# Twelve slots for the tiles of an expert kernel, and another order of its requests around the padding

## The chip, the cores and the metric

The kernel runs on one core of a Trainium2 chip. The metric is the time of one execution on the device in microseconds, as the median of several runs.

## What is computed

Sixteen sequences of 128 tokens with 128 features go through a conditioned LoRA projection, a gated linear attention with a residual, an expert chosen per sequence, and a mixture of eight experts with the two best of each token. The change touches the last part alone:

```python
router_logits = einsum('bth,eh->bte', x, router_w)
topk_values, topk_indices = top_k(router_logits, 2)
topk_weights = softmax(topk_values)
h1 = gelu(einsum('bth,efh->btef', x, w1) + b1)
expert_outputs = einsum('btef,ehf->bteh', h1, w2) + b2
mixed = sum(take(expert_outputs, topk_indices) * topk_weights)
```

2,048 tokens times two choices give 4,096 rows to compute. Rows of one expert are padded to whole tiles of 128, which gives at most 39 tiles.

## The kernel before, in words

The work comes in four groups of four sequences. A group runs through projections (TensorE), a scan over eight states (VectorE, L688), key-value products (GpSimd, L389), normalisation, the expert of the sequence, and the ranking of the tokens by expert (VectorE). Its token rows are then **scattered** by GpSimd (L411, eight indirect DMAs a group) into the table `routed` in DRAM, sorted by expert. A row carries 128 features, the place where its result belongs, and its weight.

Then come 39 **jobs**, one for each tile of 128 sorted rows. VectorE works out the lists of jobs (first row `jrow`, expert `jwex`; L808, L809) in three phases as the groups come in: jobs 0 to 8, 9 to 14, and 15 to 38 (`PHASES`, `EARLY = 15`). Only the third phase can meet rows that no token fills. For it, SyncE writes 128 padding rows behind each expert's last one (`pad_experts`, L244 to L248), and the jobs from 15 on wait until those writes and the last scatters have landed.

For job j, in turn:

- SyncE asks for the tile (`load_job`, L323, into `jin`) and for the first layer's weights, 256 KB (`load_weights`, L254, into `w1j`); for even jobs from 18 on ScalarE asks for the weights.
- TensorE transposes the tile (L1113), VectorE copies it to `jT` (L821) and the places to `jidx` (L824). TensorE applies the first layer (L1124), ScalarE the GELU (L541), TensorE the second layer (L1134) and its bias (L1136), VectorE scales the result into `res` (L830), and GpSimd **puts** it to its places in `mixed` (L420).

TensorE's order is: transpose of job j+1, first layer of job j, second layer of job j-2; this is called turn j here. Tiles, results and places have `SLOTS = 6` slots, and so have the weights. The request for tile j waits until the result of job j-6 is written. Jobs up to 17 are written out; on every engine most of the later ones run in a loop whose pass holds six jobs. The kernel's end loads the two results of every token, adds them and writes the output (L263, L948, L949, L366).

The order of SyncE's queue around the padding is written out by hand (L328 to L362).

Of the kernel before, what the change touches and what calls it, by code (L numbers as in the profile page):

```python
# [10 lines left out]
U32 = mybir.dt.uint32  # L11
# [4 lines left out]
P = 128  # L16
# [19 lines left out]
SLOTS = 2 * RING  # L36
# [15 lines left out]
assert JOBS % SLOTS == RING and EARLY % SLOTS == RING and EARLY + RING == 3 * SLOTS  # L52
# [7 lines left out]
def adaln_attn_ffn_kernel(nc, xT, x_rows, w_first, w_rest, w_spread, w_upgate, w_down, w_down_d, w_1, w_2, small, cond_row, cond_T,  # L60
# [6 lines left out]
    with ExitStack() as ctx:  # L67
# [3 lines left out]
        def sem(name):  # L71
# [97 lines left out]
        w1j = late[:, 0, 0:SLOTS * FF].rearrange("p (r f) -> p r f", r=SLOTS)  # L169
        y0 = late[:, 1, 0:NT].rearrange("p (g t) -> p g t", g=NG)  # L170
        y1 = late[:, 1, NT:2 * NT].rearrange("p (g t) -> p g t", g=NG)
        jT = x_sb[:, 0:RING * P].rearrange("p (r c) -> p r c", r=RING)
        actT = x_sb[:, RING * P:RING * (P + FF)].rearrange("p (r c) -> p r c", r=RING)
        jin = wdd[:, 0:SLOTS * ROW].rearrange("p (r c) -> p r c", r=SLOTS)
        res = wdd[:, SLOTS * ROW:SLOTS * (ROW + P)].rearrange("p (r c) -> p r c", r=SLOTS)
# [15 lines left out]
            pads_ready pe_jx pe_jh pe_jo jT_ready gelu_done added tanh_done up_gated""".split()  # L191
# [3 lines left out]
        s_put_idx = [sem(f"s_put_idx{r}") for r in range(SLOTS)]  # L195
        s_put_res = [sem(f"s_put_res{r}") for r in range(SLOTS)]
# [4 lines left out]
        s_w1j = [sem(f"s_w1j{r}") for r in range(SLOTS)]  # L201
# [22 lines left out]
        def up_bank(j, r):  # L224

            if isinstance(j, int) and j < EARLY:
                return (B_XVQ[1], B_HKA[1])[j % 2]
            return (B_HKA[1], B_XVQ[0], B_XVQ[1])[r]

        def down_place(j, r):  # L230

            if isinstance(j, int) and j < ONE_OUT:
                return B_XVQ[0][:, 0:P]
            return (B_Y, B_ROW[0], B_ROW[1])[r][:, 0:P]
# [15 lines left out]
        def load_weights(eng, j, r, used):  # L250
            e = eng.value_load(jwex[0:1, bass.ds(j, 1)], min_val=0, max_val=E - 1)  # L251
            if used is not None:
                eng.wait_ge(S["pe_jh"], used)
            eng.dma_start(w1j[:, r, :], w_1[bass.ds(e, 1), :, :].rearrange("e p f -> p (e f)")).then_inc(s_w1j[r], 16)  # L254
# [1039 lines left out]
```

## Time and profile before

| | us |
|---|---|
| median of 3 runs | 239.38 (239.27 to 239.49) |
| the profiled execution | 239.61 |
| its span in the profile | 237.3 |
| TensorE busy in the span | 186.3 (78%) |
| VectorE busy | 129.4 (55%) |
| GpSimd busy | 120.4 (51%) |
| ScalarE busy | 92.0 (39%) |

The profile is one execution. PE is TensorE, PEld its weight loads, DVE VectorE, ACT ScalarE, POOL GpSimd, SP SyncE; SPq is the queue in which SyncE issues DMAs. A matrix product of two float32 tiles shows as two matmuls a tile (x8 for the four tiles of a layer). Times in the trace count from the span's start. The names of tiles are those of the memory they lie in: `wdd` holds the job tiles and results, `x_sb` the transposed tiles and the GELU's output, `state` the weights and the loaded results, `w` the second layer's weights.

### The profile page before, as it was taken

The numbers are of one execution on the slowest core, as the hardware profiler recorded it, in microseconds if no ns is written. First come the engines' busy times: TensorE is split into PE (matmuls) and PEld (weight loads), VectorE is DVE, ScalarE is ACT, GpSimd is POOL, SyncE is SP. The second block draws the span as 40 slices with busy tenths as digits, with TensorE's granted clock in tenths as the row PEclk, the third lists the DMA queues.
The fourth block names the chain that finished last, engine by engine and source line by source line (L and its number), as shares of the span: only waits on it lengthen the run. The fifth ranks groups of instructions, "written<-read, shape, count | busy, mean of one in ns | idle before, by whom it ended". The sixth has DMA issues, their size and how long they took to land.

```text
span 237.3 us, 5527 instructions
## 1 busy us (share of the span) xinstructions
PE 186.3 (78%) x1322; PEld 149.5 (63%) x1323; DVE 129.4 (55%) x421; ACT 92.0 (39%) x262; POOL 120.4 (51%) x125
## 2 busy tenths in 40 slices
PE   0998889899699837986999997049999999999300
PEld 0242534496359526874899986049989898999200
DVE  0238993789999998894752873002233233322145
ACT  2343304532762243132743563004545445555000
POOL 5026489269667947730476177703444434444500
PEclk9999977999999985895899999758999999999855
DMA  5927399499929961164234263346755556461087
GB/s 145 381 81 216 118 271 336 138 267 330 388 107 262 307 220 58 48 207 133 74 112 114 68 159 101 101 131 198 205 166 171 152 148 220 142 194 33 20 295 235
DMA packets 28580, 41.84 MB, mean 176 GB/s; under 512 B 4195, under 2 KB 13928, under 8 KB 28169
## 3 DMA queue, kind: packets, MB, share of 16 engines
q1 hardware_dynamic: 23632, 33.29, 46.8%
q0 software_dynamic: 2336, 4.31, 5.6%
q10 hardware_dynamic: 2588, 3.96, 4.8%
q8 instruction: 10, 0.16, 0.3%
q14 instruction: 14, 0.11, 0.2%
HBM read 34.18 MB, written 7.82 MB: 177 GB/s over the span
## 4 chain that ended last, share of the span: by engine, by line
PE 45%; DMA 17%; DVE 14%; SPq 10%; issue 7%; POOL 3%; ACT 2%; ACTq 0%; POOLq 0%; DVEq 0%
PE bank L1124 10%; PE bank L1134 9%; DMA wdd<-routed 8%; PE bank L1010 7%; DVE state L688 3%; DMA state<-v_rows 3%; DMA state<-mixed 2%; PE bank L1113 2%; PE bank L1026 2%; DMA x_sb<-xT 2%; DVE prod L695 2%; SPq L251 2%; SPq L247 2%; POOL state L389 2%; SPq L254 2%
## 5 line engine op out<-in xcount | busy, mean ns | idle before, releaser
L541 ACT ACTIVATE x_sb<-bank,small_sb 128x128 f32<-128x128 f32 x156 | 44.7, 369 | 52.2 <-PE bank L1124 51.7
L420 POOL DMA_INDIRECT mixed<-wdd,jidx x39 | 37.9, 972 | 48.9 <-DVE wdd L830 43.3
L1124 PE MATMUL bank<-x_sb,state 128*128 128x128 f32 x312 | 44.0, 286 | 0.0
L389 POOL TENSOR_TENSOR state<-state,k_sb 128x512 f32<-128x512 f32 x29 | 35.9, 1271 | 15.5 <-DMA state<-v_rows 15.5
L1134 PE MATMUL bank<-w,x_sb 128*128 x312 | 43.1, 282 | 0.0
L1124 PEld LDWEIGHTS bank<-x_sb,state 128*128 128x128 f32 x312 | 40.0, 201 | 0.4
L830 DVE TENSOR_SCALAR wdd<-bank,wdd 128x128 f32<-128x128 f32 x39 | 13.7, 350 | 47.3 <-PE bank L1136 47.1
L1134 PEld LDWEIGHTS bank<-w,x_sb 128*128 128x128 f32 x312 | 38.7, 195 | 1.0 <-issue 0.6
L688 DVE TENSOR_TENSOR_SCAN state<-bank,state 128x512 f32<-128x512 f32 x32 | 38.6, 1215 | 0.2
L411 POOL DMA_INDIRECT routed<-rows,slot x32 | 31.6, 986 | 13.0 <-issue 9.6
L1113 PE MATMUL bank<-small_sb,wdd 128*128 128x128 f32 x39 | 12.0, 307 | 14.9 <-DMA wdd<-routed 13.8
L1010 PE MATMUL bank<-x1T,wug 128*128 128x128 f32 x128 | 20.2, 306 | 1.4 <-ACT x1T L499 1.3
L821 DVE COPY x_sb<-bank 128x128 f32<-128x128 f32 x39 | 11.2, 287 | 18.0 <-PE bank L1113 17.5
L695 DVE TENSOR_TENSOR prod<-state,bank 128x512 f32<-128x512 f32 x32 | 21.0, 669 | 0.0
L1010 PEld LDWEIGHTS bank<-x1T,wug 128*128 128x128 f32 x128 | 17.8, 214 | 3.2 <-issue 3.0
L1113 PEld LDWEIGHTS bank<-small_sb,wdd 128*128 128x128 f32 x39 | 5.7, 147 | 18.9 <-DMA wdd<-routed 11.7
L1026 PE MATMUL bank<-wd,hid 128*128 x64 | 14.2, 309 | 0.0
L994 PE MATMUL bank<-prod,small_sb 128*32 128x512 f32 x64 | 10.1, 701 | 2.4 <-DVE prod L695 2.4
L512 ACT ACTIVATE c_sb<-bank 128x128 f32<-128x128 f32 x16 | 4.4, 278 | 17.2 <-PE bank L1032 17.2
L961 PE MATMUL bank<-x_sb,wf 128*128 128x512 f32 x8 | 6.3, 876 | 6.0 <-DMA x_sb<-xT 6.0
L1026 PEld LDWEIGHTS bank<-wd,hid 128*128 128x128 f32 x64 | 9.8, 193 | 0.9 <-issue 0.8
L1028 PEld LDWEIGHTS bank<-wd,hid 128*128 128x128 f32 x64 | 9.7, 192 | 0.0
(151 smaller groups left out, 245.5 us busy)
## 6 DMA issues: line engine op xcount, KB each, us to landing
state<-v_rows SPq DMA_DIRECT2D x29, 256.0 KB, 5.2
state<-w SPq DMA_DIRECT2D x28, 256.0 KB, 2.8
wug<-w_upgate SPq DMA_DIRECT2D x16, 256.0 KB, 5.6
state<-w ACTq DMA_DIRECT2D x11, 256.0 KB, 3.0
wdd<-routed SPq DMA_DIRECT2D x39, 65.0 KB, 2.6
w<-w SPq DMA_DIRECT2D x1, 2048.0 KB, 9.5
wdd<-w_down_d SPq DMA_DIRECT2D x1, 1024.0 KB, 8.6
v_rows<-v_sb SPq DMA_DIRECT2D x4, 256.0 KB, 2.1
```

What stands on the lines that cost most here:

```text
L389: pool.tensor_tensor(state[:, g % 2, e, :], state[:, g % 2, e, :], k_sb[:, grp(g)], ALU.mult).then_inc(S["kv_ready"], 1)
L411: pool.indirect_dma_start(out=routed, out_offset=bass.IndirectOffsetOnAxis(ap=slot[:, g % 2, i, k:k + 1], axis=0), in_=rows[:, g % 2, i, k ...
L420: pool.indirect_dma_start(out=mixed, out_offset=bass.IndirectOffsetOnAxis(ap=jidx[:, r:r + 1], axis=0), in_=res[:, r, :], in_offset=None, ...
L541: last = act.activation(actT[:, r, c * P:(c + 1) * P], up_bank(j, r)[:, c * P:(c + 1) * P], ACT.Gelu, bias=b1[:, bass.ds(e * FC + c, 1)])
L688: dve.tensor_tensor_scan(st, hka(g)[:, :], st, 0.0, ALU.mult, ALU.add).then_inc(S["scanned"], 1)
L695: dve.tensor_tensor(prod[:, e, :], state[:, g % 2, e, :], xvq(g)[:, :], ALU.mult).then_inc(S["prod_ready"], 1)
L830: dve.tensor_scalar(res[:, slot_n, :], down_place(j, r), jin[:, slot_n, P + 1:ROW], None, ALU.mult).then_inc(s_put_res[slot_n], 1)
L1010: pe.matmul(bank[:, c * P:(c + 1) * P], wug[:, half * GB + n, c * P:(c + 1) * P], x1T[:, n * P:(n + 1) * P], start=(c == 0), stop=False, s ...
L1026: pe.matmul(bank[:, 0:P], hid[:, r, c * P:(c + 1) * P], w_of_c[:, 0:P], start=(c == 0), stop=False, skip_group_check=True)
L1113: pe.transpose(J_X[:, 0:P], jin[:, slot_n, 0:P], ident).then_inc(S["pe_jx"], 1)
L1124: last = pe.matmul(up_bank(j, r)[:, c * P:(c + 1) * P], w1j[:, slot_n, c * P:(c + 1) * P], jT[:, r, :], start=(c == 0), stop=(c == FC - 1) ...
L1134: pe.matmul(down_place(j, r), actT[:, r, c * P:(c + 1) * P], w2[:, bass.ds(e * (FC * P) + c * P, P)], start=(c == 0), stop=False)
```

## The change

It has five parts.

- Tiles, results and places get twelve slots, weights keep six (`SLOTS = 4 * RING`, `WEIGHTS = 2 * RING`). Job tiles move from `wdd` into `x_sb`, transposed tiles and GELU outputs from `x_sb` into `prod`; results stay in `wdd`. Counters for places and results, one for each slot before, become one each (`idx_ready`, `res_ready`).
- SyncE asks for four weights instead of six ahead of tile 0, for tiles 9 to 14 and for weights 9, 10, 11 and 13 ahead of the padding; ScalarE asks for the weights of all even jobs from 12 on.
- All loops over jobs and the one over the paddings are written out.
- GpSimd sends six instead of four of group 0's scatters ahead of group 3's key-value products.
- The eight scatters of group 3 go out in one go, without puts among them.

```diff
-SLOTS = 2 * RING
+SLOTS = 4 * RING
+WEIGHTS = 2 * RING
...
-        jT = x_sb[:, 0:RING * P].rearrange("p (r c) -> p r c", r=RING)
-        actT = x_sb[:, RING * P:RING * (P + FF)].rearrange("p (r c) -> p r c", r=RING)
-        jin = wdd[:, 0:SLOTS * ROW].rearrange("p (r c) -> p r c", r=SLOTS)
-        res = wdd[:, SLOTS * ROW:SLOTS * (ROW + P)].rearrange("p (r c) -> p r c", r=SLOTS)
+        jin = x_sb[:, 0:SLOTS * ROW].rearrange("p (r c) -> p r c", r=SLOTS)
+        res = wdd[:, 0:SLOTS * P].rearrange("p (r c) -> p r c", r=SLOTS)
+        job_sb = prod[:, :, :].rearrange("p e t -> p (e t)")
+        jT = job_sb[:, 0:RING * P].rearrange("p (r c) -> p r c", r=RING)
+        actT = job_sb[:, RING * P:RING * (P + FF)].rearrange("p (r c) -> p r c", r=RING)
...
         def pad_experts(eng):
             eng.wait_ge(S["pads_ready"], 1)
-            with eng.Fori(0, E) as e:
-                r = eng.value_load(padr[0:1, bass.ds(e, 1)], min_val=0, max_val=DUMMY - P)
+            for e in range(E):
+                r = eng.value_load(padr[0:1, e:e + 1], min_val=0, max_val=DUMMY - P)
                 eng.dma_start(routed[bass.ds(r, P), :], pad[:, :]).then_inc(S["s_padrow"], 16)
...
+        def act_loads(j):
+
+            return j >= ONE_OUT and j % 2 == 0
...
+            def load_job(j):
+                row = sp.value_load(jrow[0:1, j:j + 1], min_val=0, max_val=DUMMY + (E - 2) * P)
+                if j >= SLOTS:
+                    sp.wait_ge(S["res_ready"], j - SLOTS + 1)
+                sp.dma_start(jin[:, j % SLOTS, :], routed[bass.ds(row, P), :]).then_inc(s_job[j % SLOTS], 16)
...
-            for j in range(SLOTS):
-                weights_of(j)
+            for j in range(4):
+                load_weights(sp, j)
             sp.wait_ge(s_scatter[0], 16 * GB * TOPK)
             sp.wait_ge(s_scatter[1], 16 * GB * TOPK)
-            for j in range(SLOTS):
-                load_job(j, j, 0)
-            for j in range(SLOTS, PHASES[1][0]):
-                weights_of(j)
-                load_job(j, j % SLOTS, j // SLOTS)
+            for j in range(4):
+                load_job(j)
+            for j in range(4, PHASES[1][0]):
+                load_weights(sp, j)
+                load_job(j)
             sp.wait_ge(S["jobs_ready"], 2)
-            for j in range(PHASES[1][0], ONE_OUT):
-                weights_of(j)
-                if j == PHASES[1][0]:
-                    sp.wait_ge(s_scatter[0], 2 * (16 * GB * TOPK))
-                load_job(j, j % SLOTS, j // SLOTS)
+            sp.wait_ge(s_scatter[0], 2 * (16 * GB * TOPK))
+            for j in range(PHASES[1][0], EARLY):
+                load_job(j)
+                if not act_loads(j):
+                    load_weights(sp, j)
             pad_experts(sp)
-            for j in range(ONE_OUT, EARLY):
-                weights_of(j)
-                load_job(j, j % SLOTS, j // SLOTS)
             sp.wait_ge(S["jobs_ready"], 3)
...
+            sp.wait_ge(S["s_padrow"], 16 * (E + 1))
+            sp.wait_ge(s_scatter[1], 2 * (16 * GB * TOPK))
+            for j in range(EARLY, JOBS):
+                load_job(j)
+                if not act_loads(j):
+                    load_weights(sp, j)
...
-            scatter(0, range(0, 2))
+            scatter(0, range(0, 3))
             key_value(3)
             root(2)
-            scatter(0, range(2, GB))
+            scatter(0, range(3, GB))
             scatter(1, range(GB))
             root(3)
             scatter(2, range(GB))
             for j in range(4):
-                put(j, 1)
-            for i in range(GB):
-                scatter(3, range(i, i + 1))
-                put((4 + i) % SLOTS, (4 + i) // SLOTS + 1)
...
+                put(j)
+            scatter(3, range(GB))
+            for j in range(4, JOBS):
+                put(j)
...
-            with pe.Fori((EARLY + RING) // SLOTS, JOBS // SLOTS) as u:
-                for i in range(SLOTS):
-                    j, r = u * SLOTS + i, i % RING
-                    job_in(j + 1, (i + 1) % SLOTS, u + (i + 1) // SLOTS)
-                    job_up(j, r, i, u, j - 2)
-                    job_down(j - 2, (r - 2) % RING, (i + 1) % SLOTS, u if i < SLOTS - 1 else u + 1)
-            for j in range(JOBS - RING, JOBS + 2):
-                if j + 1 < JOBS:
-                    turn(j + 1)
-                if j < JOBS:
-                    up(j)
-                down_of(j - 2)
```

SyncE's queue around the padding, before: the request for tile 11 (L320, L323), then the loop over the paddings (L246 to L248, eight passes).

```order
L320 TENSOR_LOAD jrow
L320 ISA x2
L323 ISA [waits s_put_res5]
L323 DMA wdd<-routed 128x130
L246 UNCONDITIONAL_BRANCH [waits pads_ready]
L246 ISA
L247 TENSOR_LOAD padr
L247 ISA x2
L248 ISA
L248 DMA routed<-pad 128x130
L246 REGISTER_ALU
L246 COMPARE_AND_BRANCH
```

The same place with the change: the requests for weights 13 (L251) and tile 14 (L322, L325), then the first padding (L244, L245).

```order
L251 ISA [waits pe_jh]
L251 DMA state<-w 128x512
L322 TENSOR_LOAD jrow
L322 ISA x2
L325 ISA [waits res_ready]
L325 DMA x_sb<-routed 128x130
L244 TENSOR_LOAD padr [waits pads_ready]
L244 ISA x2
L245 ISA
L245 DMA routed<-pad 128x130
```

Tiles 12 to 14 moved ahead of the padding, and a padding has lost its register step and branch. Behind the last padding, with the change, stands the request for tile 15:

```order
L245 DMA routed<-pad 128x130
L322 TENSOR_LOAD jrow [waits s_scatter1,s_padrow,jobs_ready]
L322 ISA x2
L325 ISA [waits res_ready]
L325 DMA x_sb<-routed 128x130
```

It waits for the landing of the paddings and scatters with nothing between; before, the requests for weights and tiles 12 to 14 stood between.

GpSimd's queue with the change, from group 3's square root (L390, L392) on; L400 are scatters, L409 puts. Before, a put stood behind every second of the last eight scatters.

```order
L390 TENSOR_SCALAR var<-mv 128x4 [waits var_ready]
L392 TENSOR_TENSOR rstd<-var,minus_half 128x4 [waits var_eps]
L400 DMA routed<-rows,slot 18304x130 [waits rows_ready,slot_ready,brow_zero]
L400 DMA routed<-rows,slot 18304x130 x7
L409 DMA mixed<-wdd,jidx 4096x128 [waits res_ready,idx_ready] x4
L400 DMA routed<-rows,slot 18304x130 [waits rows_ready,slot_ready,brow_zero]
L400 DMA routed<-rows,slot 18304x130 x7
L409 DMA mixed<-wdd,jidx 4096x128 [waits res_ready,idx_ready] x35
```

The first eight scatters are group 2's, the second eight group 3's; the 39 puts are otherwise in their old order.

## Rows read from the trace of the kernel before

**Rows 1.** The page: busy tenths of TensorE in 40 equal slices of the span.
```profile
PE   0998889899699837986999997049999999999300
```

**Rows 2.** Waits: engine, line, releaser: us in total, times, longest us.
```profile
PE bank L1113 <- DMA wdd<-routed: 13.8, 7, 10.6
```

**Rows 3.** Timeline of TensorE around the long wait: start us, us, what [idle before].
```profile
146.74 0.22 PE L1136 MATMUL bank<-brow,ones 128*128 x1
157.54 0.47 PE L1113 MATMUL bank<-small_sb,wdd 128*128 128x128 f32 x1 [10.58 <-DMA wdd<-routed]
...
163.62 0.28 PE L1113 MATMUL bank<-small_sb,wdd 128*128 128x128 f32 x1
...
165.63 0.30 PE L1113 MATMUL bank<-small_sb,wdd 128*128 128x128 f32 x1
```

**Rows 4.** Timeline of SyncE's queue, 131 to 164 us.
```profile
133.14 0.34 SPq L254 DMA_DIRECT2D state<-w  x1
...
141.90 11.11 SPq L248 DMA_DIRECT2D routed<-pad  x8
...
155.30 0.36 SPq L323 DMA_DIRECT2D wdd<-routed  x1
...
162.37 0.34 SPq L323 DMA_DIRECT2D wdd<-routed  x1
```

**Rows 5.** Timelines of SyncE's queue, ScalarE and TensorE at the first jobs.
```profile
101.08 5.92 SPq L254 DMA_DIRECT2D state<-w  x6
107.83 2.90 SPq L323 DMA_DIRECT2D wdd<-routed  x3
...
108.44 0.60 ACT L495 ACTIVATE y_sb<-bank 128x512 f32<-128x512 f32 x1 [0.91 <-PE bank L994]
110.31 0.45 PE L1113 MATMUL bank<-small_sb,wdd 128*128 128x128 f32 x1 [1.93 <-DMA wdd<-routed]
```

**Rows 6.** Timeline of VectorE: the last instructions of the second and third list.
```profile
132.18 0.21 DVE L809 SCALAR_TENSOR_TENSOR jrow<-jst,first_row,jno 1x6 int32<-1x6 f32 x1
...
142.12 0.23 DVE L809 SCALAR_TENSOR_TENSOR jrow<-jst,first_row,jno 1x24 int32<-1x24 f32 x1
```

**Rows 7.** Timeline of GpSimd: products of group 3, square root, last scatter.
```profile
73.50 7.43 POOL L389 TENSOR_TENSOR state<-state,k_sb 128x512 f32<-128x512 f32 x6 [1.05 <-DMA state<-v_rows]
...
86.31 0.23 POOL L401 TENSOR_SCALAR var<-mv 128x4 f32<-128x4 f32 x1 [2.65 <-DVE mv L712]
...
150.60 0.97 POOL L411 DMA_INDIRECT routed<-rows,slot  x1 [0.30 <-issue]
```

**Rows 8.** The tile requests of line L323, all 39, from issue to landing.
```profile
DMA to landing us min/median/max: 1.8/2.6/4.0
```

**Rows 9.** Windows: us, busy PE, PEld, DVE, ACT, POOL, granted clock, DMA share, GB/s.
```profile
157.50:161.30 3.80, 3.76 (x18) 3.70 (x19) 0.35 (x2) 1.14 (x4) 0.00 (x0) 0.50 0.51 157
```

**Rows 10.** A tile in the chain that ended last; TensorE's transposes of jobs 25, 26, 27, 38.
```profile
183.60 3.93 DMA wdd<-routed
...
187.65 0.32 PE L1113 MATMUL bank<-small_sb,wdd 128*128 128x128 f32 x1 [0.19 <-DMA wdd<-routed]
...
190.09 0.28 PE L1113 MATMUL bank<-small_sb,wdd 128*128 128x128 f32 x1
...
192.05 0.28 PE L1113 MATMUL bank<-small_sb,wdd 128*128 128x128 f32 x1
...
215.39 0.28 PE L1113 MATMUL bank<-small_sb,wdd 128*128 128x128 f32 x1
```

**Rows 11.** Timeline of VectorE: one instruction, in group 1 and in group 2.
```profile
61.19 1.25 DVE L758 TENSOR_TENSOR oh<-small_sb,place_of 128x64 f32<-128x64 f32 x1
...
84.55 0.23 DVE L758 TENSOR_TENSOR oh<-small_sb,place_of 128x64 f32<-128x64 f32 x1
```

**Rows 12.** Timelines of GpSimd and SyncE's queue: the last put, the load of results.
```profile
223.22 0.97 POOL L420 DMA_INDIRECT mixed<-wdd,jidx  x1 [0.30 <-issue]
...
225.44 2.23 SPq L263 DMA_DIRECT2D state<-mixed  x5
```

More of the change, by code:

```diff
@@ L548, in early_gelu @@
                         act.wait_ge(S["jobs_ready"], phase + 1)
-                gelu(j, j % RING, j - 2 if j >= RING else None)
-            def next_weights(j, r):
-                load_weights(act, j + SLOTS, r, None)
+                e = act.value_load(jwex[0:1, j:j + 1], min_val=0, max_val=E - 1)
+                act.wait_ge(S["pe_jh"], j + 1)
+                if j >= RING:
+                    act.wait_ge(S["pe_jo"], j - RING + 1)
+                for c in range(FC):
+                    last = act.activation(actT[:, r, c * P:(c + 1) * P], up_bank(j)[:, c * P:(c + 1) * P], ACT.Gelu,
+                                          bias=b1[:, bass.ds(e * FC + c, 1)])
+                last.then_inc(S["gelu_done"], 1)
             act.wait_ge(S["s_wr"], 16)
@@ L1107, in _, with turn @@
             reduce_y(0, 0, True)
-            def job_in(j, slot_n, t):
-                pe.wait_ge(s_job[slot_n], t * 16 + 16)
-                if not (isinstance(j, int) and j == 0):
-                    pe.wait_ge(S["jT_ready"], j)
-                pe.transpose(J_X[:, 0:P], jin[:, slot_n, 0:P], ident).then_inc(S["pe_jx"], 1)
-            def expert_of(j):
-                return pe.value_load(jwex[0:1, bass.ds(j, 1)], min_val=0, max_val=E - 1)
-            def job_up(j, r, slot_n, t, before):
-                pe.wait_ge(s_w1j[slot_n], t * 16 + 16)
+            def turn(j):
+                for phase, (first, n) in enumerate(PHASES):
+                    if j == first:
+                        pe.wait_ge(S["jobs_ready"], phase + 1)
+                pe.wait_ge(s_job[j % SLOTS], 16 * (j // SLOTS) + 16)
+                if j:
+                    pe.wait_ge(S["jT_ready"], j)
+                pe.transpose(J_X[:, 0:P], jin[:, j % SLOTS, 0:P], ident).then_inc(S["pe_jx"], 1)
@@ L1120, in job_up, with up @@
+            def up(j):
+                pe.wait_ge(s_w1j[j % WEIGHTS], 16 * (j // WEIGHTS) + 16)
                 pe.wait_ge(S["jT_ready"], j + 1)
-                if before is not None:
-                    pe.wait_ge(S["gelu_done"], before)
+                if j == EARLY + 1:
+                    pe.wait_ge(S["res_ready"], ONE_OUT)
+                if j >= 2:
+                    pe.wait_ge(S["gelu_done"], j - 1 if j <= EARLY else j - 2)
                 for c in range(FC):
-                    last = pe.matmul(up_bank(j, r)[:, c * P:(c + 1) * P], w1j[:, slot_n, c * P:(c + 1) * P], jT[:, r, :],
+                    last = pe.matmul(up_bank(j)[:, c * P:(c + 1) * P], w1j[:, j % WEIGHTS, c * P:(c + 1) * P], jT[:, j % RING, :],
@@ L1154, in both @@
-            def both(j):
-                for phase, (first, n) in enumerate(PHASES):
-                    if j + 1 == first:
-                        pe.wait_ge(S["jobs_ready"], phase + 1)
-                turn(j + 1)
-                up(j)
+                if j:
+                    pe.wait_ge(S["res_ready"], j if j < ONE_OUT else j - RING + 1)
+                for c in range(FC):
+                    pe.matmul(down_place(j), actT[:, j % RING, c * P:(c + 1) * P],
+                              w2[:, bass.ds(e * (FC * P) + c * P, P)], start=(c == 0), stop=False)
@@ L1160, in both @@
+                pe.matmul(down_place(j), ones[:, :], brow[:, bass.ds(e * P + B2O, P)],
+                          start=False, stop=True).then_inc(S["pe_jo"], 1)
+            def both(j):
+                if j + 1 < JOBS:
+                    turn(j + 1)
+                if j < JOBS:
+                    up(j)
                 if j >= 2:
```

176 lines of the change are left out of this document (49 added, 127 removed).

## The prediction

> **What bounds the kernel now.** I began with the page's slices [rows 1]: TensorE is busy nine tenths nearly everywhere, except for a hole in slices 24 to 26, which is 142 to 160 us. The waits [rows 2] name it: TensorE waited 13.8 us in seven pieces for a job's tile, 10.6 us of them at once. The timeline of TensorE shows where: the last matmul of one turn at 146.74, then nothing until job 12's transpose at 157.54 [rows 3]. SyncE's queue shows why [rows 4]: from 141.90 to 153.0 it issues the eight paddings, 11.11 us, and job 12's tile is asked for behind them, at 155.30, though its list of jobs had been ready since 132.39 (the end of the instruction in [rows 6]). The padding guards only jobs 15 and up. So the bound there is not a transfer but the order of one queue.
>
> A second, smaller hole of the same kind: job 0's transpose waits 1.93 us for its tile, which SyncE asks for behind six weight loads [rows 5]. A third kind lies in the long run of jobs. A job costs 1.96 us when nothing is late (190.09 to 192.05 [rows 10]), but from job 15's transpose (165.63 [rows 3]) to job 38's (215.39 [rows 10]) 23 jobs took 49.76 us, 2.16 each. In the chain one such loss reads: the tile was asked for at 183.60, when a slot of six came free, took 3.93 us, and job 25's transpose started at 187.65, with its successor 2.44 us later [rows 10].
>
> **The change, step by step.** I follow two clocks, SyncE's and TensorE's, to job 15's transpose, the first that needs the padding in both kernels.
>
> *Start of the jobs.* Four weight loads instead of six precede tile 0. Six took 5.92 us, so one is (5.92-0.34)/5 = 1.12; tile 0 is asked for at 107.83-2.24 = 105.6 instead of 107.83 and lands near 108.0, taking the old 110.31-107.83 = 2.5 as the upper end. TensorE frees at about 108.4 (ScalarE's copy of y starts at 108.44) and can transpose y when that copy ends, at 109.04; now it does so a quarter of a microsecond behind job 0's transpose, which started at 110.31 [rows 5]. Gain **s = 1.5 us**, handed on because TensorE waits for nothing but short steps from there to 142. Ends: 0 (something else was due) and 3 (the matmuls behind the stall also run sooner at the full clock).
>
> *Two more scatters ahead of group 3's key-value products.* One takes 0.97 us with 0.30 idle ahead of it, so the two take 2.55 us of GpSimd; the products had waited 1.05 us for their load anyway, so they start 1.5 later, and the square root behind them had 2.65 us of idle time ahead of it [rows 7]. Cost nothing; the cover is that idle time, and if it were gone up to 1.5 us would fall on the residual.
>
> *Ahead of the padding.* The second list's ten requests (tiles 9 to 14, weights 9, 10, 11, 13) now stand before it; weights 12 and 14 are ScalarE's. The first goes out at 133.14 as before, 0.75 after the list [rows 4, 6]. Weights 13, the ninth, are due at 133.14+8x1.12 = 142.1 and wait for job 7's first layer, three turns before the one that ends at 146.96 [rows 3], so done by 140: no wait. Ten at 1.12 put the first padding at 144.3, later than now.
>
> *The padding written out.* Eight now take 11.11 us, (11.11-0.34)/7 = 1.54 each [rows 4]; they hold the same register load, check and issue as a tile request, plus the loop's own steps, so written out I take 1.12. The last goes out at 144.3+7x1.12 = 152.2. The new cost is naked: tile 15 stands right behind the wait for the padding to land, where six requests used to cover it. A write of this sort landed within 2.2 us (GpSimd's last put 223.22, first load of results 225.44 [rows 12]): 154.4. Then 0.75 to the request and 2.2 to land as tile 12 did (155.30 to 157.54): **job 15's transpose at 157.35-s = 155.9**, not 165.63.
>
> *Scatters in one go.* The last scatter of group 3 was issued at 150.60 [rows 7], with three puts among the eight; without them it goes out 3x1.27 = 3.8 us sooner, before s, so the padding stays the last to land. The puts behind wait up to 10 us, but with twelve slots VectorE first needs one of them back at job 16. Cost nothing.
>
> *TensorE meanwhile.* Jobs 12 to 14 run straight on: transposes at 146.8, 148.75, 150.7 and ready for job 15 at 152.7, all less s. It then idles 157.35-152.7 = 4.7 us instead of 10.6. After the old stall the granted clock was 0.50 [rows 9], the lower of its two levels (1.2 GHz), and the three jobs from 157.54 to 165.63 took 8.09 us instead of 5.88. I expect that price, 2.2 us, once more, behind job 15; both ends are 0 and 2.2.
>
> *From job 15 to 38.* A tile no longer waits for a slot; SyncE's only brake is the odd job's weights, free when a first layer six jobs back is done. It needs 1.5 requests a job, 1.7 us, under 1.96, and lands in 1.8 to 4.0 us [rows 8], against about 12 us of lead. So 23 x 1.98 = 45.5 instead of 49.76: **4.2 us**; ends 0 and 4.7.
>
> *Loops.* On TensorE, ScalarE and VectorE the written-out form takes away a register step and a branch per six jobs. The run of 1.96 lies inside a loop, so I give it nothing. The row in question is job 25, the head of a loop pass: 2.44 us [rows 10], but a late tile explains it. The Trainium skill ("Runtime: NRT & Kernel Launch", "Instruction fetch mechanics") says that a taken branch out of the fetched window stalls for a fetch, and that straight code is fetched ahead. By that rule three pass heads at about 0.5 us would be part of the 4.2 us and the sum would be the same.
>
> **Sum.** 165.63-155.9 = 9.8, less 2.2 for the clock, plus 4.2: 11.8 us. The tail behind job 38's transpose is untouched. The profiled execution took 239.61 around its span of 237.3, 0.2 above the median of 239.38: 239.38-11.8 = **227.6 us**.
>
> **Rivals.**
> *Full clock:* 4.7 us of idle time do not bring the lower clock; 225.4. Against it: 1.93 us of wait at job 0 already had slow matmuls around it. 8%.
> *The small stalls stay:* if the tiles' lateness came from crowded DMA engines, not from slots, the pace stays 2.16: 231.8. For it: landing of up to 4.0 us [rows 8]. Against: the request itself followed a slot's release. 13%.
> *The padding ends later:* the pitch stays 1.54, +3.4, or the landing is slow. In the old kernel it was hidden until about 161.6, 8.9 us after the last issue, so up to 6.7 more than I took. 231 to 234. 9%.
> *Slower, by straight code:* VectorE shows a 0.2 us instruction that took 1.25 [rows 11], a stall of 1.0 us that no wait explains, in straight code. If each of the 18 jobs that leave TensorE's loop met one on the path, +18: 245.6. It decides from 11.8/18 = 0.66 us a job. Against it: jobs 13 and 14 stand in straight code before as well, and from one transpose to the next, 163.62 to 165.63, they took 2.01 us [rows 3]. 3%.
> *The change does not do what it says:* tile 15 is held by something as late as now, a scatter or the third list. The list was ready at 142.35 [rows 6] and the scatters move forward. 1%.
>
> **Numbers.** My case has 66%. Its own range is 224.5 to 230.0, from s of 0 to 3, the clock's 2.2 and a pitch of 1.12 to 1.18 over 18 requests (the latter is (162.37-155.30)/6 [rows 4]). Taking in the small stalls and half of the late padding gives 224.0 to 232.5. The median repeats within 0.1 us, and about 0.2% (0.5 us) is what a measurement can tell from no change: faster 96%, same 1%, slower 3%.
>
> **What would show it.** Right: tile 12 asked for before the first padding; eight paddings in some 8.2 us; one wait of 4 to 5 us for a tile at job 15, near 156, and the lower clock after it; no wait for tiles behind; 23 jobs in 45 to 46.5 us; job 0's transpose near 108.4. Wrong: a wait of 8 us or more at job 15 (padding or landing mis-sized), or a pace of 2.1 with short waits for tiles (slots were not it), or with none (issue or fetch).

## The result, and the profile after

The changed kernel takes **226.88 us** (median of 4 runs, 225.80 to 230.02), the kernel before 239.32 us beside it (238.60 to 239.49, 4 runs): a ratio of 0.947, 95% interval 0.941 to 0.953. The profiled execution took 226.13 us around a span of 224.2, with a mean granted clock of 0.911; before it was 239.61 around 237.3.

The page, busy tenths in 40 slices:

```profile
PE   0897899899979943997899998953999999999100
...
PEclk9999976999999995599799999996799999999855
```

The hole of [rows 1] has shrunk to slices 26 and 27, counted from 0 as there, and behind it TensorE is at nine tenths until the jobs end. The waits (engine, line, releaser: us in total, times, longest) hold what is left of [rows 2]:

```profile
DVE wdd L798 <- PE bank L1094: 47.4, 37, 3.3
...
PE bank L1070 <- issue: 6.2, 1, 6.2
```

L1070 is the transpose of a job (L1113 before), L1094 the bias row that ends a turn. Seven waits of 13.8 us have become a single one; VectorE waits only for TensorE, which bounds the jobs. "Issue" says that the profile shows no releaser, and SyncE's queue names it (start us, us; L251 weights, L325 tiles, L245 paddings):

```profile
99.11 3.63 SPq L251 DMA_DIRECT2D state<-w  x4
103.57 3.63 SPq L325 DMA_DIRECT2D x_sb<-routed  x4
...
130.21 0.34 SPq L251 DMA_DIRECT2D state<-w  x1
...
139.62 0.34 SPq L325 DMA_DIRECT2D x_sb<-routed  x1
140.73 8.72 SPq L245 DMA_DIRECT2D routed<-pad  x8
152.78 0.36 SPq L325 DMA_DIRECT2D x_sb<-routed  x1
```

Tile 14 is asked for at 139.62, ahead of the first padding; eight paddings take 8.72 us (11.11 in [rows 4]); tile 15 goes out at 152.78, 3.67 us after the last of them (140.73+8.72-0.34 = 149.11). TensorE's timeline, as [rows 3] and [rows 10]:

```profile
106.14 0.48 PE L1070 MATMUL bank<-small_sb,x_sb 128*128 128x128 f32 x1
...
148.34 0.22 PE L1094 MATMUL bank<-brow,ones 128*128 x1
154.73 0.45 PE L1070 MATMUL bank<-small_sb,x_sb 128*128 128x128 f32 x1 [6.17 <-issue]
158.60 0.42 PE L1070 MATMUL bank<-small_sb,x_sb 128*128 128x128 f32 x1
161.36 0.28 PE L1070 MATMUL bank<-small_sb,x_sb 128*128 128x128 f32 x1
163.32 0.28 PE L1070 MATMUL bank<-small_sb,x_sb 128*128 128x128 f32 x1
...
202.50 0.28 PE L1070 MATMUL bank<-small_sb,x_sb 128*128 128x128 f32 x1
```

Job 0's transpose waits no longer for its tile (106.14; it waited 1.93 us in [rows 5]). The wait stands at job 15. Jobs 15 and 16 then take 3.87 and 2.76 us, and from job 17 (161.36) to job 38 (202.50) it is 1.96 us each, 21 times. Windows of the wait, of the turn behind it and of the steady stretch (us, busy PE, PEld, DVE, ACT, POOL, granted clock, DMA share, GB/s):

```profile
148.56:154.70 6.14, 0.00 (x0) 0.00 (x0) 0.35 (x1) 0.63 (x3) 4.13 (x5) 0.90 0.45 145
154.70:158.60 3.90, 3.87 (x18) 3.80 (x19) 0.35 (x2) 1.14 (x4) 0.00 (x0) 0.50 0.45 109
161.30:202.50 41.20, 41.20 (x381) 40.96 (x379) 12.78 (x63) 24.00 (x86) 19.96 (x21) 1.00 0.62 180
```

After the wait the clock is again at its lower level, as in [rows 9]; in the steady stretch it is full, and TensorE has no gap. GpSimd (the answer to [rows 7]):

```profile
72.33 9.86 POOL L378 TENSOR_TENSOR state<-state,k_sb 128x512 f32<-128x512 f32 x8
84.38 0.22 POOL L390 TENSOR_SCALAR var<-mv 128x4 f32<-128x4 f32 x1 [2.19 <-DVE mv L678]
```

Group 3's products start without a wait, and the square root still sits idle for 2.19 us ahead: the two scatters moved cost nothing.

**Where 13 us of span went.** I cut each span at three points that both kernels have: SyncE's first weight request, job 15's transpose, job 38's transpose.

| us | before | after | gain | forecast |
|---|---|---|---|---|
| start to first weight request | 101.08 | 99.11 | 2.0 | 0 |
| to job 15's transpose | 64.55 | 55.62 | 8.9 | 9.8 |
| to job 38's transpose | 49.76 | 47.77 | 2.0 | 4.2-2.2 = 2.0 |
| to the end of the span | 21.9 | 21.7 | 0.2 | 0 |

The middle rows are the change: 10.9 us, 11.1 with the tail, against 11.8 forecast, though one profile against one still holds about 1 us of chance either way (below). The first row is not. Nearly all the code ahead of that request is the same in every kernel of this study, and over 14 profiles the request fell anywhere from 99.11 (this one, the earliest) to 102.94 us; the gain of 2.0 is chance, and the runs hold more of it than 0.1 us. So below, profiles are compared from the first weight request on, and the medians only beside the kernel before on the same chip.

**The spread behind that request.** It goes with TensorE's clock. In the eleven profiles with four weights ahead of tile 0, job 3's transpose stands 12.8 us behind the first request where the granted clock from job 0 to 3 was 1.00 (three profiles), 13.7 to 14.0 us where it was 0.77 to 0.79 (four, the change among them), and 14.9 us where it was 0.66 to 0.71 (four). The code up to there is the same in all of them but for the number of slots, which no job before the seventh needs.

### The profile page after: what moved, and what is told of

It reads as the page before. It is cut to its first block, busy times and chain, and to the rows that moved or that the text cites. A ratio compares the mean times of both kernels' runs of the same rounds, so it can differ in the third digit from the quotient of the medians.

```text
span 224.2 us, 5334 instructions
## 1 busy us (share of the span) xinstructions
PE 181.6 (81%) x1322; PEld 148.7 (66%) x1322; DVE 126.5 (56%) x421; ACT 91.6 (41%) x261; POOL 120.1 (54%) x125
## 4 chain that ended last, share of the span: by engine, by line
PE 64%; DVE 10%; issue 8%; DMA 8%; POOL 5%; ACT 3%; SPq 0%; ACTq 0%; POOLq 0%
PE bank L1080 16%; PE bank L1092 15%; PE bank L964 6%; POOL state L378 3%; PE bank L948 3%; DMA state<-mixed 2%; PE bank L1070 2%; PE bank L980 2%; PE bank L915 2%; DMA state<-v_rows 2%; DMA x_sb<-xT 2%; DVE state L654 2%; PE bank L992 2%; POOL xr L385 2%; DVE prod L661 2%
## 5 line engine op out<-in xcount | busy, mean ns | idle before, releaser
L527 ACT ACTIVATE prod<-bank,small_sb 128x128 f32<-128x128 f32 x156 | 44.5, 368 | 41.7 <-PE bank L1080 41.1
L409 POOL DMA_INDIRECT mixed<-wdd,jidx x39 | 37.8, 969 | 40.0 <-DVE jidx L791 29.0
L1080 PE MATMUL bank<-prod,state 128*128 128x128 f32 x312 | 43.7, 286 | 0.0
L1092 PE MATMUL bank<-w,prod 128*128 x312 | 42.0, 280 | 0.0
L798 DVE TENSOR_SCALAR wdd<-bank,x_sb 128x128 f32<-128x128 f32 x39 | 13.7, 350 | 47.5 <-PE bank L1094 47.4
L1080 PEld LDWEIGHTS bank<-prod,state 128*128 128x128 f32 x312 | 40.3, 202 | 0.1
L1092 PEld LDWEIGHTS bank<-w,prod 128*128 128x128 f32 x312 | 38.8, 196 | 0.0
L400 POOL DMA_INDIRECT routed<-rows,slot x32 | 31.5, 984 | 11.8 <-issue 8.4
L1070 PE MATMUL bank<-small_sb,x_sb 128*128 128x128 f32 x39 | 11.7, 299 | 7.6 <-issue 6.2
L788 DVE COPY prod<-bank 128x128 f32<-128x128 f32 x39 | 11.1, 284 | 10.4 <-PE bank L1070 10.3
L1070 PEld LDWEIGHTS bank<-small_sb,x_sb 128*128 128x128 f32 x39 | 5.8, 148 | 9.8 <-issue 9.4
```

What stands on the lines that cost most here:

```text
L400: pool.indirect_dma_start(out=routed, out_offset=bass.IndirectOffsetOnAxis(ap=slot[:, g % 2, i, k:k + 1], axis=0), in_=rows[:, g % 2, i, k ...
L409: pool.indirect_dma_start(out=mixed, out_offset=bass.IndirectOffsetOnAxis(ap=jidx[:, r:r + 1], axis=0), in_=res[:, r, :], in_offset=None, ...
L527: last = act.activation(actT[:, r, c * P:(c + 1) * P], up_bank(j)[:, c * P:(c + 1) * P], ACT.Gelu, bias=b1[:, bass.ds(e * FC + c, 1)])
L1070: pe.transpose(J_X[:, 0:P], jin[:, j % SLOTS, 0:P], ident).then_inc(S["pe_jx"], 1)
L1080: last = pe.matmul(up_bank(j)[:, c * P:(c + 1) * P], w1j[:, j % WEIGHTS, c * P:(c + 1) * P], jT[:, j % RING, :], start=(c == 0), stop=(c = ...
L1092: pe.matmul(down_place(j), actT[:, j % RING, c * P:(c + 1) * P], w2[:, bass.ds(e * (FC * P) + c * P, P)], start=(c == 0), stop=False)
```

## The experiments

The theory, as it stood then: the order of SyncE's queue made the long hole, and the wait for a slot the small ones. The first rival says that the paddings' shorter pitch did it, the second that written-out loops (a fetch or a branch less) did it. All kernels are the changed kernel with an edit, but that of experiment 5, which is the kernel before with one; 2, 11 and 12 put several together. Line numbers move by a few between them.

**1. Six slots (e1_six_slots).**

```diff
-SLOTS = 4 * RING
+SLOTS = 2 * RING
```

> The changed kernel with six slots instead of twelve; order of requests and straight code as changed. If the slots carry the steady stretch and the requests ahead of the padding (my theory): tile 14 is asked for only when the result of job 8 is there, the paddings start some 3 us later, job 15's transpose moves from 154.7 to about 158, short waits for tiles come back, and the 23 jobs from 15 to 38 take about 4 us more. About 234 us. If the written-out loops carried the steady stretch: the pace stays at 1.96 and the time is about 230. If slots did nothing at all: 227.

Measured: 241.23 us (10 runs) against 239.41, ratio 1.007 (1.003 to 1.011): slower than the kernel before, 7 us above what I expected. The profiled execution was the longest of the ten (244.46). Its VectorE, SyncE's queue and TensorE show what I had missed:

```profile
151.31 0.15 DVE L791 COPY jidx<-x_sb 128x1 uint32<-128x1 uint32 x1 [7.26 <-DMA mixed<-wdd,jidx]
```

```profile
155.85 8.58 SPq L245 DMA_DIRECT2D routed<-pad  x8
166.61 0.36 SPq L325 DMA_DIRECT2D x_sb<-routed  x1
```

```profile
145.41 0.28 PE L1070 MATMUL bank<-small_sb,x_sb 128*128 128x128 f32 x1
153.96 0.42 PE L1070 MATMUL bank<-small_sb,x_sb 128*128 128x128 f32 x1
```

GpSimd sends its eight scatters from 138.70 to 147.65 and the puts only from 148.93. With six slots, VectorE must have the place of a job six back returned by its put: it waits 7.26 us, TensorE behind it (job 11 at 145.41, job 12 at 153.96), the release of tile 13's slot, SyncE behind that, and so the paddings, which now begin at 155.85. In the prediction I had written that VectorE with twelve slots first needs one back at job 16, and stopped there; with six, the same edit to GpSimd's queue is a loss.

**2. Six slots, puts among the scatters as before (e5_six_slots_mixed).**

```diff
-SLOTS = 4 * RING
+SLOTS = 2 * RING
...
-            scatter(3, range(GB))
-            for j in range(4, JOBS):
+            for i in range(GB):
+                scatter(3, range(i, i + 1))
+                put(4 + i)
+            for j in range(4 + GB, JOBS):
```

> The changed kernel with six slots and with the puts of jobs 4 to 7 again among the eight scatters of group 3. The run with six slots alone took 241.2 because VectorE waited 7.3 us for a put that stood behind the scatters. If that is the whole of the surprise: the wait shrinks to about 1 us, what is left of six slots is the later tile 14 (some 3 us) and the short waits for tiles in the steady stretch (some 3 us), and the time is 232 to 235. If the six slots cost more than this in the steady stretch: 237 or above.

Measured: 235.84 us (10 runs) against 240.21, ratio 0.983 (0.978 to 0.989), 5 to 6 us better than experiment 1 (5.4 by the medians, 5.7 by the ratios). Its waits:

```profile
DVE jidx L793 <- DMA mixed<-wdd,jidx: 9.4, 5, 4.0
...
PE bank L1072 <- DMA x_sb<-routed: 4.6, 6, 1.5
PE bank L1072 <- issue: 3.7, 1, 3.7
```

Six waits of 4.6 us in all for tiles stand in TensorE, five of them (3.1 us) behind job 15, and jobs 15 to 38 take 51.71 us instead of 47.77, in written-out code. From job 17 to 38, where the clock is full again, it is 45.7 and 45.5 us with six slots and loops (the kernel before, experiment 5), 45.2 and 45.6 with six slots in written-out code (experiments 1 and 2), and 41.1 with twelve or eight. That settles two things. The small stalls of [rows 10] come from slots, and writing out loops does not remove them. There is a second place where six slots bind: VectorE still waited 9.4 us for puts, and job 15's transpose came 58.04 us behind the first weight request instead of 55.62.

**3. Twelve slots, puts among the scatters (e6_twelve_mixed).** The edit of experiment 2 without its first line.

> The changed kernel with twelve slots and the puts of jobs 4 to 7 again among the eight scatters of group 3. The last scatter goes out 3.8 us later, at about 149.5, as late as the last padding. If only the padding's landing holds tile 15: no difference, 227 to 228. If the scatters hold it: up to 2 us later, about 229.

Measured: 227.61 us, ratio 0.955 (0.945 to 0.965), against 0.947 (0.941 to 0.953) for the change: not told apart. Its last scatter goes out at 149.11, its last padding at 143.46+8.70-0.34 = 151.82, tile 15 at 155.68. Job 15's transpose is 57.03 us behind the first weight request instead of 55.62, but 1.2 us of that stand at job 11 already, ahead of the edit; from job 11 to 15 it is 14.40 against 14.20 us. With twelve slots "scatters in one go" is worth nothing that can be measured: in its direction the part I costed at nothing was right.

**4. Eight slots (e10_eight_slots).**

```diff
-SLOTS = 4 * RING
+SLOTS = 8
```

> The changed kernel with eight slots instead of twelve. If slots work through the requests that may run ahead: tile 14 waits for job 6's result (about 139), which is there, and in the steady stretch a tile has eight jobs of lead, more than the six of the weights; but VectorE again needs a put back, that of job 4 at job 12, issued at 147 to 148: a wait of a few us at most, under cover of TensorE's wait. 227 to 228, the same as twelve. If each slot counts: between 227 and 241, say 232.

Measured: 226.72 us (226.25 to 232.06, 5 runs), ratio 0.948 (0.940 to 0.955), the same as twelve. Two waits for puts remain on VectorE, 4.6 us together; they fall ahead of job 15, where TensorE has time to spare, and its wait there is 3.5 us instead of 6.2. Jobs 15 to 38 take 47.66 us.

**5. The order alone (e3_order_alone).** In the kernel before:

```diff
-            pad_experts(sp)
             for j in range(ONE_OUT, EARLY):
                 weights_of(j)
                 load_job(j, j % SLOTS, j // SLOTS)
+            pad_experts(sp)
```

> The kernel before with one edit: the requests for weights and tiles 12 to 14 stand ahead of the padding. With six slots tile 14 waits for job 8's result (about 147), so the paddings start near 148 instead of 142; TensorE runs jobs 12 to 14 meanwhile, but tile 15 is asked for near 162, and its transpose comes at about 164.2, followed by the slow-clock price of 2.2 us: within 1 us of the kernel before, 238.5 to 240. If the order alone were the gain and the slots only trimming: about 230.

Measured: 240.31 us (10 runs) against 239.41, ratio 1.000 (0.994 to 1.005). The profiled execution was the longest of the ten (242.02). SyncE's queue:

```profile
148.16 0.34 SPq L323 DMA_DIRECT2D wdd<-routed  x1
149.77 11.44 SPq L248 DMA_DIRECT2D routed<-pad  x8
162.14 0.36 SPq L254 DMA_DIRECT2D state<-w  x1
163.34 0.36 SPq L323 DMA_DIRECT2D wdd<-routed  x1
```

The six requests of jobs 12 to 14 stand ahead of the paddings, which begin 7.9 us later for it (149.77 against 141.90 [rows 4]). Tile 15 goes out at 163.34 (162.37 in [rows 4]) and job 15's transpose stands at 165.65, where it stood: TensorE's long wait has moved from job 12 to job 15, where it is 8.5 us. This corrects the theory. Up to job 15 it is the length of SyncE's queue that binds, and its order only chooses which job waits. The converse, twelve slots with the paddings in their old place, was not run: what the order adds once slots are there is not shown by itself.

**6. The paddings in a loop again (e2_pad_loop).**

```diff
-            for e in range(E):
-                r = eng.value_load(padr[0:1, e:e + 1], min_val=0, max_val=DUMMY - P)
+            with eng.Fori(0, E) as e:
+                r = eng.value_load(padr[0:1, bass.ds(e, 1)], min_val=0, max_val=DUMMY - P)
```

> The changed kernel with the eight paddings in a loop again. The pitch of a padding should go back from 1.20 to 1.54 us, seven times, so job 15's transpose and the end come 2.4 us later: about 229.3 us. If something other than the last padding's landing holds tile 15 (a scatter): no change, 226.9.

Measured: 229.81 us (226.48 to 231.41, 4 runs) against 239.41. Runs 5 us apart cannot tell the 229.3 that I expected from no change. The trace has it more finely:

```profile
142.07 11.66 SPq L245 DMA_DIRECT2D routed<-pad  x8
156.21 0.37 SPq L325 DMA_DIRECT2D x_sb<-routed  x1
```

The pitch is (11.66-0.34)/7 = 1.62 us instead of 1.20, 2.9 us over seven intervals. Job 15's transpose is 57.33 us behind the first weight request instead of 55.62: 1.7 us of the 2.9 arrive, the rest because tile 15 followed the last padding by 2.8 us here and not by 3.7. That last difference is within the spread of a padding's landing (last section), so the shorter pitch is worth 1.7 to 2.9 us of 11, and the first rival falls.

**7. Six weights ahead of tile 0 (e4_six_weights).**

```diff
-            for j in range(4):
+            for j in range(6):
                 load_weights(sp, j)
...
-            for j in range(4):
+            for j in range(6):
                 load_job(j)
-            for j in range(4, PHASES[1][0]):
+            for j in range(6, PHASES[1][0]):
```

> The changed kernel with six weight loads again ahead of tile 0. Job 0's transpose should stand about 2 us later behind group 3's sums, and that delay should be handed on to the end: about 228.9 us. If it is swallowed on the way (by the padding, which hangs on the second list): 227.

Measured: 228.72 us (226.62 to 230.23, 4 runs), ratio 0.952 (0.944 to 0.960). In the trace, of the longest of the four runs, job 0 waits for its tile again, 2.21 us, and job 15 comes 57.67 us behind the first weight request: +2.05 us, as this part was expected to give by then. A single pair of profiles doesn't fix that number. At job 11, the three profiles with six weights ahead of tile 0 stand at 43.1, 43.6 and 43.8 us, the eleven with four at 40.2 to 42.6, with means of 43.5 and 41.7: 1.7 us.

**8. TensorE kept busy in its wait (e7_keep_busy).** 24 products of the identity with itself into an unused bank, ahead of job 15's transpose; extra work, nothing is left out. They wait for the third list of jobs.

```diff
+            def keep_busy(n):
+                pe.wait_ge(S["jobs_ready"], 3)
+                for i in range(n):
+                    pe.matmul(B_W[:, 0:P], ident, ident, start=True, stop=True)
...
+                if j + 1 == EARLY:
+                    keep_busy(24)
```

> The changed kernel with 24 matmuls of the identity with itself, results unused, before TensorE's wait at job 15 (5.3 us of work in a wait of 6.2 us). If the slow matmuls behind the wait come from the clock falling while TensorE idles: the granted clock stays at 1.00, the turns behind job 15's transpose take 1.96 instead of 3.9 and 2.8 us, and the time falls by 2 to 2.7 us, to about 225. If they are slow for another reason (weights that are late): no change, 227 to 228.

Measured: 226.78 us (225.41 to 228.69), ratio 0.950 (0.937 to 0.962), which does not tell it from the change. The trace does (timeline of TensorE, then windows with the columns of above):

```profile
151.91 5.58 PE L1066 MATMUL bank<-small_sb 128*128 128x128 f32 x48
157.51 0.30 PE L1075 MATMUL bank<-small_sb,x_sb 128*128 128x128 f32 x1
160.32 0.33 PE L1075 MATMUL bank<-small_sb,x_sb 128*128 128x128 f32 x1 [0.55 <-DMA x_sb<-routed]
```

```profile
152.00:156.00 4.00, 4.00 (x39) 4.00 (x38) 0.35 (x1) 0.63 (x3) 3.08 (x4) 1.00 0.48 157
156.00:160.00 4.00, 3.75 (x32) 3.36 (x30) 0.54 (x3) 1.09 (x4) 1.20 (x2) 1.00 0.47 132
```

The clock stays at 1.00 and job 15's turn takes 2.81 us, with 0.55 of a wait in it, instead of 3.87. Jobs 15 to 38 take 45.98 us instead of 47.77. The clock's price behind the wait is therefore real. How much of it can be had back is less sure than the 1.8 us of this pair: six profiles that have the change's TensorE code and slots enough there (the change, experiments 3, 4, 6, 7 and 10) took 46.57 to 48.03 us, according to when the full clock came back, so it is 0.6 to 2.1 us. A part of the rest turns into a wait for tile 16, which was not due sooner.

**9. Real work in the wait (e8_work_ahead).** Job 14's first layer and the second layers of jobs 12 and 13 run ahead of job 15's transpose, not behind it.

```diff
+                if j + 1 == EARLY:
+                    up(j)
+                    down_of(j - 2)
+                    down_of(j - 1)
+                    turn(j + 1)
+                    return
+                if j == EARLY:
+                    turn(j + 1)
+                    up(j)
+                    return
```

> The changed kernel with TensorE's order changed at one place: the first layer of job 14 and the second layers of jobs 12 and 13 stand ahead of job 15's transpose instead of behind it. Some 2.9 us of work move into the wait, and 0.6 us are lost where the first layer of job 15 has to wait for the copy of its tile: 2.3 us less if the clock falls as before, up to 4.5 less if the shorter idle time keeps it: 222.5 to 225. If what holds the end is not TensorE's order but the requests behind tile 15: no change, 227.

Measured: 227.12 us (226.30 to 231.08), ratio 0.950 (0.938 to 0.961): no change that can be told. TensorE's timeline:

```profile
157.79 0.30 PE L1070 MATMUL bank<-small_sb,x_sb 128*128 128x128 f32 x1 [2.96 <-issue]
159.87 0.47 PE L1070 MATMUL bank<-small_sb,x_sb 128*128 128x128 f32 x1 [1.78 <-DMA x_sb<-routed]
```

```profile
160.00:163.00 3.00, 3.00 (x15) 3.00 (x16) 0.96 (x5) 0.79 (x4) 1.51 (x2) 0.50 0.53 140
```

The wait shrank from 6.17 to 2.96 us, and 1.78 of it came back at once at job 16: with no work left between two transposes, tile 16 was late, 2.25 us behind tile 15 in SyncE's queue because weights 15 stand between them. The clock fell all the same (0.50). From job 15 to 38 it took 45.89 us, 1.9 us less than in the change and 0.7 to 2.1 less than in the six profiles named there, as in experiment 8.

**10. Three paddings on ScalarE (e9_pads_split).** After its GELUs of jobs 7, 9 and 10; SyncE sends the other five.

```diff
-            pad_experts(sp)
+            pad_experts(sp, range(3, E))
...
                 gelu(j)
+                if j in (7, 9, 10):
+                    pad_experts(act, (0,) if j == 7 else (1,) if j == 9 else (2,))
```

> The changed kernel with three of the eight paddings issued by ScalarE, one each behind the GELUs of jobs 7, 9 and 10; SyncE issues five. If the length of the padding on SyncE's queue is what holds tile 15: its request comes 3x1.2 = 3.6 us sooner, TensorE's wait shrinks from 6.2 to about 2.6 us, and the time falls by 3.6 us, by up to 5.4 if the clock holds: 221.5 to 223.5. If ScalarE, which already loads weights there, falls behind with its GELUs: 225 or more.

Measured: 226.92 us (224.80 to 227.12), ratio 0.946 (0.937 to 0.955).

```profile
143.80 5.19 SPq L245 DMA_DIRECT2D routed<-pad  x5
153.17 0.36 SPq L325 DMA_DIRECT2D x_sb<-routed  x1
```

```profile
155.06 0.45 PE L1072 MATMUL bank<-small_sb,x_sb 128*128 128x128 f32 x1 [2.89 <-issue]
```

Three paddings fewer are 3.6 us of the queue, but job 15 came only 1.9 us sooner (53.70 against 55.62 us): SyncE began them 0.8 us later, in a profile whose jobs started 1 us later with the lower clock, and the last, out at 143.80+5.19-0.34 = 148.65, had landed only when tile 15 could be asked for at 153.17, 4.5 us behind. In the 3.84 us behind the 2.89 us of wait the granted clock was 0.50 once more. Shortening the wait that far did not spare it.

**11. Work ahead, and weights 15 and 17 asked for while the paddings land (e11_cover_and_ahead).** Experiment 9 with

```diff
             sp.wait_ge(S["jobs_ready"], 3)
+            load_weights(sp, EARLY)
+            load_weights(sp, EARLY + 2)
             sp.wait_ge(S["s_padrow"], 16 * (E + 1))
...
-                if not act_loads(j):
+                if j > EARLY + 2 and not act_loads(j):
                     load_weights(sp, j)
```

> The changed kernel with the work ahead of job 15 moved as in the run before, and with the requests for weights 15 and 17 ahead of SyncE's wait for the padding, so that tile 16 is asked for 1.1 us behind tile 15 instead of 2.2. If tile 16 was what ate the rest of the gain of that run (1.78 us of wait there): the stretch from job 15 to 38 falls from 45.9 to about 44 us and the whole to 224 to 225.5. If not: 227.

Measured: 225.23 us (224.33 to 226.12), ratio 0.943 (0.934 to 0.951). Tile 16 now goes out right behind tile 15, and its transpose starts 0.78 us behind job 15's; jobs 15 to 38 take 44.66 us, 3.1 less than in the change and 1.9 to 3.4 less than in the six profiles of experiment 8.

**12. All three (e12_all_three).** Experiments 10 and 11 together.

> All three together: paddings split, weights 15 and 17 under the wait, TensorE's work ahead of job 15. Tile 15 then lands at about the time TensorE is through with its work ahead, the hole at job 15 is nearly gone, and from job 14's transpose on a job costs 1.96 us: 24 of them end 8 us sooner than in the changed kernel. 218.5 to 221 if ScalarE keeps up; 223 to 225 if it doesn't.

Measured: **223.39 us** (222.13 to 225.78, 4 runs) against 238.97, ratio 0.931 (0.921 to 0.941). It is the fastest kernel of the study by its ratio and its median, though its interval overlaps that of experiment 11 and ends where that of the change begins; its time is above the 218.5 to 221 that I had expected. ScalarE kept up: jobs 11 to 14 took 5.92 us, three times 1.97. The chain that ended last, SyncE's queue and TensorE say why:

```profile
146.50 4.16 DMA routed<-pad
150.67 0.26 SPq L322
...
152.49 2.92 DMA x_sb<-routed
155.46 0.33 PE bank L1074
```

```profile
151.39 4.74 SPq L325 DMA_DIRECT2D x_sb<-routed  x5
```

```profile
154.51 0.30 PE L1074 MATMUL bank<-small_sb,x_sb 128*128 128x128 f32 x1 [1.67 <-issue]
```

The last padding takes 4.16 us to land, and SyncE asks for tile 15 at 151.39, as soon as it has. Job 15's transpose stands 3.12 us behind that request, and the 2.92 us in the chain are tile 16's, for job 16's transpose at 155.46. So the landings, not the length of SyncE's queue, bound this stretch now. The hole is not gone either: TensorE waits 1.67 and 0.64 us for tiles 15 and 16, and from 155 to 159 its granted clock is 0.67. Whether the weights 15 and 17 asked for behind the last padding slow its landing was not tested; without them, in experiment 10, it was 3.8 us.

## Why the prediction was right, and where its terms were off

**The bound.** SyncE's queue was it, and with tiles 12 to 14 ahead of the padding one wait is left, at job 15, as written. But "the order of one queue" was the wrong name for it: experiment 5 has that order and gains nothing. In the kernel before two things ended at nearly the same time: tile 15's request at 162.37 [rows 4], which with 2.2 us of landing is 164.6, and the jobs 12 to 14 behind their late start, 165.63 [rows 3]. Taking away the second alone leaves the first. The sum came out right because I had followed SyncE's clock request by request, so that each saving of the queue's length was in it.

Of the 8.9 us, 2.3 stand at job 11 already and belong to the start of the jobs. From job 11 to 15 it took 14.20 us instead of 20.80, 6.6 less. Of these the pitch gives 1.6, or up to 2.9 (experiment 6: 15.81), and slots 2.4 to 2.6 (experiment 2: 16.77, against 14.40 in experiment 3, which differs by slots alone, and 14.20 in the change). The other 1.1 to 2.6 us have one candidate, an estimate that was not run by itself: weights 12 and 14, now ScalarE's, and weights 15, now behind tile 15, are three requests fewer ahead of it, 3.3 us at the 1.10 between requests in the timeline, less what the landing costs now that nothing covers it.

**Start of the jobs.** Tile 0 was asked for 4.46 us behind the first weight request, forecast 4.5. The gain s measured 2.0 us at job 3 and 2.3 at job 11, once the 2.0 of the start are taken off, not 1.5; it lies inside the ends of 0 and 3. Over all 14 profiles it is 1.7 us at job 11 (experiment 7), so most of the difference from 1.5 may be the spread that goes with the clock.

**To job 15.** From the first weight request on, forecast against measured in us:

| | forecast | measured |
|---|---|---|
| first padding | 41.7 | 41.6 |
| last padding | 49.6 | 50.0 |
| tile 15's request | 52.6 | 53.7 |
| job 15's transpose | 54.8 | 55.6 |

The mis-sized terms are the pitch, (8.72-0.34)/7 = 1.20 instead of 1.12 (0.5 us over seven intervals), and the landing, some 2.9 us instead of 2.2 (0.7 us); the larger s and the tile's landing, 1.95 instead of 2.2, hide part of both. The landing was taken from a put at the end of the kernel, when little else was under way; in the middle it was 1.7 to 4.2 us over eleven profiles, so that the agreement within 0.7 us in this one is partly luck. TensorE's wait was 6.17 us, not 4.7: it was ready 0.7 us sooner and job 15 came 0.8 later. None of that is the rival of a late padding, whose price started at 3.4. (By its own pitch that price should have been 7x0.42 = 2.9, as eight paddings have seven intervals.)

**Scatters in one go.** Cost nothing, measured nothing (experiment 3). The cover that I named, twelve slots, is worth more than I thought: with six the edit costs 5 to 6 us (experiments 1 and 2).

**The clock.** It fell, as forecast, and the rival of the full clock with its 8% did not occur. Jobs 15 and 16 took 3.87+2.76 = 6.63 us instead of 3.92: 2.7 us rather than 2.2. In the six profiles of experiment 8 this price lay between 1.5 and 3.0 us.

**From 15 to 38.** 47.77 us; less the clock's 2.7 it is 45.1 = 23 x 1.96, where I had 45.5. The two errors cancel and the term was 2.0 as forecast; that it came out to the tenth is luck. My sign of "23 jobs in 45 to 46.5 us" failed, since I had left the clock's price out of it though it falls into the same 23 jobs. That the stalls stay without slots is shown by experiment 2 (51.71 us, or 2.15 a job without the clock's 2.2). The rival of crowded DMA engines falls too, as the DMA share is 0.62 here at a pace of 1.96 and was 0.56 in the kernel before (190 to 215.4 us) with its stalls.

**Loops.** Nothing, as given. The pace is the same 1.96 us in written-out code as it was inside the loop [rows 10]. The rule on fetches (the Trainium skill, "Runtime: NRT & Kernel Launch", "Instruction fetch mechanics") would have put three pass heads into the 4.2 us. The traces have no need of it, since six slots in straight code lose as much from job 17 to 38 (45.2 and 45.6 us) as six slots in loops (45.7 and 45.5); but no run put twelve slots into a loop, so a small part for fetches stays open. The rival of straight code that stalls is rejected: not one of 21 steady turns is longer than 1.96 us.

**The measurement.** I wrote that the median repeats within 0.1 us. Over 39 runs of the kernel before, beside the experiments, single times lay from 236.83 to 243.12 and the medians of three sets at 239.41, 240.21 and 238.97. The part of 2.0 us by which the start came sooner, and 0.7 us of the median against the forecast, are within that and prove nothing. By the ratio's interval the gain is 11.3 to 14.0 us, and the forecast of 11.8 lies in it; that the median came within 0.7 us of the forecast is in part luck. The ends that I gave for my own case were also added up loosely: its terms at their ends give 223.9 to 230.2, not 224.5 to 230.0.

## What to carry to other kernels

When a wait names a DMA, follow the queue that issues it request by request: changing its order may only move the wait to another job (experiment 5), and the gain here came from fewer, cheaper or earlier requests and from slots that let them go. Before one queue's order is changed, count how long its waiting instructions may hold a buffer of another engine: sending eight scatters in one go cost nothing measurable with twelve slots and 5 us with six, and eight slots ran as fast as twelve. A landing measured once, at the quiet end of a kernel, is not a value for a transfer in the middle of it (2.2 against 1.7 to 4.2 us). And a difference between two profiles counts only beyond what profiles of the same code show.

## What the runs showed that I had not expected

- The landing of a padding, 128 rows of 130 values, was 1.7 to 4.2 us in the middle of the kernel: by the time from the last issue to tile 15's request, less 0.75 us, 2.9 (change), 1.8 and 1.7 (six slots, experiments 1 and 2), 2.1 (paddings in a loop), 2.3 to 3.5 (experiments 3, 4, 7, 8 and 9) and 3.8 (three on ScalarE), and 4.16 as one piece of a chain. What sets it is open.
- TensorE's granted clock was at its lower level after a wait of 2.89 us too (experiment 10), not only after 6.17 or 10.6, and at 0.67 on average over the 4 us behind waits of 1.67 and 0.64 us (experiment 12); filled with matmuls, the same place kept 1.00 (experiment 8). Matmuls that do nothing are a cheap cover where nothing better is at hand, here for 0.6 to 2.1 us.
- The same instructions ahead of the jobs ended up to 3.8 us apart in 14 profiles, and the first jobs behind them stood at three places within 2.2 us, which went with the clock that was granted there. The 1.0 us stall of VectorE [rows 11] is absent in the changed kernel, and in experiment 5, whose code up to there is that of the kernel before, down to the line: all four instances took 0.21 to 0.23 us. One profile's stall is no property of the code.
